# Regrouping the sums of a two-layer transformer's first FFN loop, and one small VectorE operation fewer

**Profile.** How to read it: one execution, slowest core, us unless ns; L and a number is a source line. 1 busy time by engine, 2 the same in 40 slices (tenths; PEclk the granted TensorE clock), 3 DMA queues, 4 the chain that set the end, 5 groups by cost and what they waited for, 6 DMA issues and landing times.

```text
span 518.0 us, 11316 instructions; the slowest of 8 cores (513.4 to 518.0 us)
## 1 busy us (share of the span) xinstructions
PE 438.6 (85%) x4672; PEld 222.8 (43%) x4672; DVE 411.4 (79%) x752; ACT 279.7 (54%) x360; POOL 122.3 (24%) x168
## 2 busy tenths in 40 slices
PE   3878687978858999999999999997477569989996
PEld 2433233333334444444444454456244345445453
DVE  6428987889699999999999974687698796488565
ACT  3433454663467877987779772344376565422011
POOL 4511232648420000000000000614938570000000
PEclk9998577997969999999999999999686796999999
DMA  8962100003201011110110202885200540000000
GB/s 228 287 137 76 32 2 2 3 3 25 67 1 42 4 43 42 43 42 3 43 42 3 63 1 67 245 264 166 60 9 24 164 166 2 3 0 1 1 22 20
DMA packets 28835, 31.71 MB, mean 61 GB/s; under 512 B 12528, under 2 KB 18288, under 8 KB 28528
## 3 DMA queue, kind: packets, MB, share of 16 engines
q1 hardware_dynamic: 27920, 30.39, 21.2%
q10 hardware_dynamic: 864, 0.59, 0.5%
HBM read 26.63 MB, written 0.52 MB: 52 GB/s over the span
## 4 chain that ended last, share of the span: by engine, by line
PE 58%; DVE 24%; issue 5%; DMA 4%; ACT 3%; POOL 3%; SPq 2%; ACTq 2%; DVEq 0%; POOLq 0%
PE turn L1697 11%; PE score L1400 10%; PE score L2237 7%; DVE a_Mx L765 6%; PE turn L989 5%; PE score L1405 4%; PE score L1707 3%; PE score L973 2%; PE score L959 2%; PE turn L1688 2%; DVE dq_unit L1983 2%; PE score L2258 2%; DMA select<-in_own_rows 2%; PE score L945 2%; PE turn L907 2%
## 5 line engine op out<-in xcount | busy, mean ns | idle before, releaser
L1377 ACT ACTIVATE nf_compared<-nf_vn,nf_offset 128x1536 f16<-128x1536 f32 x70 | 106.9, 1570 | 1.6 <-DVE ao L824 1.6
L699 ACT ACTIVATE a_PT<-score 128x1024 f32<-128x1024 f32 (+3 forms) x80 | 64.4, 810 | 62.8 <-PE score L973 43.4
L765 DVE TENSOR_REDUCE a_Mx<-score 128x2 f32<-128x256 f32 (+2 forms) x96 | 79.8, 859 | 19.0 <-PE score L945 18.5
L1367 DVE TENSOR_SCALAR nf_compared<-nf_vn 128x1536 f16<-128x1536 f32 x80 | 75.9, 950 | 0.0
L1400 PE MATMUL score<-nf_compared,nf_diag 64*64 64x512 f16 x800 | 73.4, 393 | 2.5 <-DVE nf_compared L1367 2.5
L973 PE MATMUL score<-a_Qst,a_Kst 50*128 50x256 f16 (+5 forms) x256 | 33.1, 304 | 31.3 <-DVE a_Mx L765 21.3
L1405 PE MATMUL score<-nf_compared,nf_diag 64*64 64x256 f16 x800 | 56.7, 273 | 0.0
L1970 POOL TENSOR_TENSOR nf_compared<-nf_compared,arena 128x256 f32<-128x256 f32 (+1 forms) x10 | 8.0, 830 | 179.3 <-DMA nf_compared<-in_w 179.3
L959 PE MATMUL score<-a_Kst,a_Qst 48*128 48x128 f16 (+2 forms) x192 | 34.6, 367 | 15.0 <-DMA a_Qst<-a_qs 10.2
L611 POOL TENSOR_SCALAR_AFFINE_SELECT a_PT<-a_PT 128x256 f32<-128x256 f32 x64 | 29.7, 481 | 48.3 <-ACT a_PT L699 47.9
L1400 PEld LDWEIGHTS score<-nf_compared,nf_diag 64*64 64x64 f16 x800 | 23.5, 108 | 38.5 <-issue 21.0
(11 more groups left out here) (255 smaller groups left out, 1011.8 us busy)
## 6 DMA issues: line engine op xcount, KB each, us to landing
nf_raw<-in_w SPq DMA_DIRECT2D x22, 256.0 KB, 4.1
dq_unit<-in_w SPq DMA_DIRECT2D x5, 1024.0 KB, 12.5
arena<-in_w SPq DMA_DIRECT2D x1, 2816.0 KB, 20.3
w_raw<-in_wqkv SPq DMA_DIRECT2D x4, 512.0 KB, 8.6
xres<-in_w SPq DMA_DIRECT2D x2, 1024.0 KB, 9.5
ao<-in_w SPq DMA_DIRECT2D x2, 1024.0 KB, 8.2
nf_vn<-in_wqkv SPq DMA_DIRECT2D x4, 384.0 KB, 5.3
nf_compared<-in_w SPq DMA_DIRECT2D x3, 512.0 KB, 7.3
```

The lines of the kernel that those rows point to most:

```text
L699: act.activation(PT[hh][:, :, chunk_at[c]:chunk_at[c] + chunk_n[c]], score[pair_of["T", s, hh, c]][:, :, 0:chunk_n[c]], ACT.Exp, scale=sca ...
L765: dve.tensor_reduce(Mx[:, u, :, e, qt], score[pair_of["S", g, hh, t]][:, :, s_at[qt]:s_at[qt] + KEYS * (qt + 1)], AX.X, ALU.max).then_inc( ...
L1367: dve.tensor_scalar(over[place % len(over)], unit.vn[i % 2][:, :], NF4_BOUNDS[k], first, ALU.is_le if k < ZERO else ALU.is_gt, ALU.mult).t ...
L1377: act.activation(signs[made % len(signs)], unit.vn[i % 2][:, :], ACT.Sign, scale=SIGN_LINES[n][0], bias=self.offset[:, n:n + 1]).then_inc( ...
```

**Timings so far.**

- time, median of 3 (lowest to highest): 520.91 us (520.72 to 521.7)
- the profiled execution: 519.97 us, span of its slowest core (core 1) 518.0 us
- spans of the cores: 513.4 to 518.0 us
- TensorE busy: 438.6 us, 85%
- VectorE busy: 411.4 us, 79%
- ScalarE busy: 279.7 us, 54%
- busy in one stage of the loop, 230.60 to 246.70 us: TensorE 16.10, VectorE 15.60, ScalarE 13.12 us
- mean granted TensorE clock: 0.914 (1.00 in the loop's later stages)

**Reference program.**

```python
def nf4_quant_dequant(w):            # BLOCKSIZE 64, 16 codes
    flat = w.reshape(-1, BLOCKSIZE)
    absmax = jnp.max(jnp.abs(flat), axis=1, keepdims=True)
    normalized = flat / jnp.where(absmax == 0, 1.0, absmax)
    bounds = (NF4_CODE[:-1] + NF4_CODE[1:]) * 0.5
    idx = jnp.searchsorted(bounds, normalized)
    return (NF4_CODE[idx] * absmax).reshape(shape)
dq1, dq2, dq3 = (nf4_quant_dequant(w) for w in (w1, w2, w3))
gate = jnp.einsum('bsd,hd->bsh', x, dq1)      # D = 512, H = 1376
up = jnp.einsum('bsd,hd->bsh', x, dq2)
h = jax.nn.silu(gate) * up
return jnp.einsum('bsh,dh->bsd', h, dq3)
```

**Change tried.** Four edits, all in the first FFN's loop. On TensorE, from stage 3 on, the sums of positions 7 to 9 become one stretch with `down(0)` behind it and `back(i - 1, 1)` directly behind that, and positions 10 to 14 become one stretch with `down(1)` behind it: five stretches of sums in place of seven. On VectorE the last mask of a unit is made ahead of the next unit's normalisation. In `bound` the factor WS0 is folded into the square, so that one operation of 128 x 1 goes, and `qscale` comes from HS / WS0. The count of steps that others wait for falls from 6 to 5.

```diff
--- before.py
+++ after.py
@@ -1230,7 +1230,7 @@
 
 
 
-            LEN, LEN_Q = 3, 6
+            LEN, LEN_Q = 3, 5
             UNIT = 3 * D
 
             def __init__(self, ctx, n):
@@ -1297,7 +1297,7 @@
                 bound = Chain(dve, self.s_q, self.LEN_Q * i)
                 dve.wait_ge(self.s_am, 64 * (i + 1))
                 am = am12o[:, :, :].rearrange("p a b -> p (a b)")
-                bound(dve.tensor_tensor(sq[:, :], am, am, ALU.mult), False)
+                bound(dve.scalar_tensor_tensor(out=sq[:, :], in0=am, scalar=WS0, in1=am, op0=ALU.mult, op1=ALU.mult), False)
                 yield
                 bound.ready()
                 bound(dve.tensor_reduce(qq[:, :], sq[:, :].rearrange("p (a b) -> p a b", a=2), AX.X, ALU.add), False)
@@ -1306,11 +1306,8 @@
                 bound(dve.tensor_scalar(qm[:, 0:1], qq[:, 0:1], qq[:, 1:2], 1e-30, ALU.max, ALU.add), False)
                 yield
                 bound.ready()
-                bound(dve.tensor_scalar(qm[:, 1:2], qm[:, 0:1], WS0, None, ALU.mult), False)
-                yield
-                bound.ready()
-                bound(dve.reciprocal(self.qinv[:, i:i + 1], qm[:, 1:2]), False)
-                bound(dve.tensor_scalar(self.qscale[:, i:i + 1], qm[:, 0:1], HS, None, ALU.mult), False)
+                bound(dve.reciprocal(self.qinv[:, i:i + 1], qm[:, 0:1]), False)
+                bound(dve.tensor_scalar(self.qscale[:, i:i + 1], qm[:, 0:1], HS / WS0, None, ALU.mult), False)
                 yield
 
             def normalise(self, e, i, w3_in):
@@ -1620,9 +1617,9 @@
                             weights_low(i - 1, 0)
                         if older:
                             h_low(i - 2)
+                        mask(7)
                         if i + 1 < HT0:
                             w12_in.normalise(dve, i + 1, w3_in)
-                        mask(7)
                         if old:
                             weights_low(i - 1, 1)
                         some(None)
@@ -1732,15 +1729,13 @@
                         down_back(i - 1)
                         sums(i, range(5, 7))
                         back(i - 1, 0)
-                        sums(i, range(7, 9))
+                        sums(i, range(7, 10))
                         if i >= 3:
                             down(0, [i - 3])
-                        sums(i, range(9, 10))
                         back(i - 1, 1)
-                        sums(i, range(10, 12))
+                        sums(i, range(10, len(STEPS)))
                         if i >= 3:
                             down(1, [i - 3])
-                        sums(i, range(12, len(STEPS)))
 
                     hidden(LAST, 0, GATE(LAST), s_g)
                     hidden(LAST, 1, UP(LAST), s_u)
```

**After the run.** About level: a run takes 0.5% more time than it did.

The changed kernel took 523.87 us (median of 12 runs), the kernel before 521.5 us (12 runs on the same chip). The ratio is 1.005, 95% interval 1.0032 to 1.0068: 2.6 us slower, between 1.7 and 3.5 us. That is slower by more than the 0.2% of the forecast's bound. One run in which half the cores had a much lower granted clock (569.31 us) is left out of the ratio.

The account below looks back on a forecast made before the run. TensorE looked like the bound, stages repeating every 16.1 us, but a ScalarE loop to sign 6 ran nearly as long, with about 0.4 us slack. The terms: 520.9 + 2.2 - 0.4 = 522.7 us, range 520.3 to 524.0.

Parts of the forecast that it names:

- the 0.2% of the forecast's bound: Whole kernel time: a result within 0.2% counted as unchanged, chance 0.15, against 0.17 faster and 0.68 slower.
- A second loop beside the full engine: First FFN's loop: ScalarE, gapless from the down transposes through sign 6, has about 0.4 us slack against TensorE.
- Fewer stretches of sums save 0.4 us a stage of TensorE's work: TensorE, eight stages: two merges save 0.2 us each, but ahead of sign 6's sum, so TensorE only waits there.
- Eight stages at +0.27 us, +2.2 us in all: First FFN's loop: the second down product behind sign 6's sum delays the gate product, lengthening each of eight stages.
- The earlier mask helps only in stages without a down product: VectorE's last mask: stage 2 regains about 0.4 us of TensorE's 1.43 us wait, limited by sign 6.
- The early stages give back 0.4 us: Stages 1 and 2: the earlier mask gives -0.4 us together; stage 1 is alike but held by VectorE.
- The dropped operation falls into slack: VectorE: the operation dropped, 0.14 us, falls into that engine's slack.
- The opposing case, 517.5 us if sign 6 comes early enough: First FFN's loop: all 16 merged stretches pay, 3.3 us, giving 517.5 us; faster had chance 0.17.

**Why the prediction had the cause and the direction, and sized the loss too low.**

**Main cause.** The second down product was put behind the last sum of a unit. It used to run while ScalarE was making the last mark of the unit, sign 6; now TensorE idles 0.72 us for that mark, and then still has the product (0.65 us) ahead of the gate product, behind which, in TensorE's fixed order, stand the next down transposes that start ScalarE's next run of signs. Each steady stage grew from 16.11 to 16.43 us although TensorE's busy time in it fell from 16.11 to 15.71 us. With the rest of the change kept and only this product put back between the sums, a stage took 15.88 us and the kernel 518.31 us, 0.7% less than before (ratio 0.9929, 0.9901 to 0.9957).

**A second loop beside the full engine: held.** The forecast said that TensorE only looks like the bound, and that ScalarE's run from the down transposes to sign 6 has about 0.4 us of slack against it. Before, sign 6 was ready at 246.09 and its sum started at 246.50. TensorE's wait for sign 6 was 0.72 us afterwards, and with sign 4 moved ahead of the wait for those transposes, on ScalarE alone, it fell to 0.40 us and the stage by the same amount to 16.12 us.

**Fewer stretches of sums save 0.4 us a stage of TensorE's work: right sign, too small, and not collected.** TensorE's busy time fell by 0.40 us, but this agrees by accident: 0.08 us of the time before was a hidden wait for the last mask, and 0.17 us of the time after is a modelled end that reaches into the wait for sign 6 (the last matmuls before it are put to 263.17, though a next sum could have started at 263.00). From start to start, against the kernel with only the mask moved, the first merge saves 0.27 us (the same points 2.21 and 1.94 us apart) and the second 0.23 us (2.96 us, and 3.64 us less the 0.91 us that the wait costs), 0.5 us a stage.

Each change between 64-row sums and 128-row work costs some 0.1 us on the way in and again on the way out in these rows: the last sum goes on to a product 0.21 us after its second half began, and to another sum after 0.11 us; a product's last matmul goes on to a sum after 0.30 us (242.54 to 242.84 before), and to transposes after 0.22 us (260.60 to 260.82). The page "TensorEngine Tiling (Array Packing)" of the Trainium skill, section Key Properties, says that a change of tiling mode makes TensorE drain; this trace agrees in that both directions cost time, 0.1 us each. The first merge alone, with the mask early and the small operation gone, does bring time in: 16.03 to 15.88 us.

**Eight stages at +0.27 us, +2.2 us in all: right sign, too small; this is the step that failed.** They took 2.72 us more, 0.34 us each. The forecast's own times gave 0.25 us (the gate product at 247.17 instead of 246.92), which it wrote as 0.27. It let sign 6's sum start 6.69 us after ScalarE's start and leave for the product 0.42 us later; the trace has 6.72 and 0.46 us, and with these 0.25 becomes 0.32 us, what a steady stage grew. A first sum after a wait takes longer from start to start than one in the middle of a run (its second half follows after 0.24 us, not 0.21 us), and the forecast had taken the latter. And it used one steady stage as the model for all: stage 3 grew by 0.43 us, as it pays the entry to 128-row work at both ends (its gate product takes 2.70 us in the chain of waits, the later ones, straight behind the down product, 2.59 us), and stage 10, which had no normalisation ahead of its last mask and so took only 16.03 us before, grew by 0.41 us.

**The earlier mask helps only in stages without a down product: did not hold.** Moved alone, it took 0.09 us off each steady stage (16.12 to 16.03 us), and with the sums regrouped it is worth 0.34 us (16.77 us without it, 16.43 us with it; the dropped operation lies in that difference too, but the regrouped kernel took 16.44 us in stage 10, where no normalisation stands ahead of the mask). The forecast named ScalarE as the one engine close behind TensorE. VectorE's last mask was closer still: it was ready at 246.09, and its sum began at 246.15, 0.05 to 0.07 us later than in an unbroken run.

**The early stages give back 0.4 us: mis-sized the other way.** They gave 0.78 us. The forecast held stage 1 to be bound by VectorE's work and gave it next to nothing, but TensorE's wait at its end was for the last mask itself: stage 1 fell from 22.58 to 21.73 us, 0.6 us of it with the mask moved alone, and ends now on a wait of 0.40 us for sign 6. Stage 2, from which the 0.4 us were to come, gave nothing (+0.07 us): TensorE's first sums came 3.10 us after the gate product's start instead of 2.70 us, behind a gap of 0.34 us that lasted until VectorE had scaled, and at its end TensorE waited 1.10 us for sign 6, where before it had waited 1.43 us for the mask.

**The dropped operation falls into slack: not quite.** In the steady stages it does (VectorE 15.61 to 15.55 us busy in a stage of 16.43 us). In stage 1, where VectorE is late and two of these operations are gone (0.14 us each, as two units have their bound made there), it is worth 0.24 us: 21.97 us with the mask moved alone, 21.73 us with the whole change, and 22.60 us, as before, with TensorE's regrouping alone.

**The sum.** The forecast had +1.8 us on a time of 520.91 us (three runs). Twelve runs put that time at 521.5 us, so the forecast time of 522.7 us is only 1.2 us above it; the times say +2.6 us (1.7 to 3.5), and 523.87 us is at the top of the range of 520.3 to 524.0. The loop's stages add up to +1.93 us in the traces, close to +1.8 us, but by luck: the growth of the eight stages was 0.5 us too small and the gain of the early ones 0.4 us too small, and these nearly cancel. The 0.7 us between traces and times isn't resolved: it is inside the interval, no instruction behind the loop was changed, and from the last gate product to the end the cores of one execution alone differ by 3 to 4 us (194.7 to 197.9 us before, 195.6 to 199.3 after). The loop's sum and the times agree within their intervals in the other kernels too: -2.6 us and -3.7 us with the product put back, +4.96 and +5.3 us with the regrouping alone, -1.04 and -1.7 us with sign 4 moved, -1.05 and -0.8 us with the mask moved alone.

**The opposing case, 517.5 us if sign 6 comes early enough: did not happen,** and moving one sign was not sufficient to make it happen. That kernel took 520.34 us, as ScalarE then waited 0.84 us for the gate weights' transposes and 0.03 us for those of the up weights, and sign 6 followed from there.

**What to carry to other kernels.**

A full engine with no gaps can still share the bound with a loop through another engine; measure the slack of that loop at the point where it returns, here 0.4 us, before moving work, and do it for every engine that feeds the last items, here VectorE too. Measure a full engine from start to start, as its busy time can hold short waits. Work that an engine does while it would otherwise wait is free, and the same work behind the awaited item is paid in full, so a merge that saves changes between 64-row and 128-row work should keep a filler ahead of the last arrival. And when one wait ahead of an idle engine is filled, look for the next wait on the same engine: it takes over after only part of the gain.

**What the runs showed that I had not expected.**

- ScalarE had 2.28 us of idle time ahead of its run, and moving one 1.5 us sign into it moved sign 6 forward by only 0.3 us, since the next inputs of the run came in their own time from TensorE.
- The first sum after a wait is followed by 128-row work 0.46 us after it began, against 0.42 us for the last sum in a run. It is a small number, but it is paid in each of eight stages.
- A busy time of 16.11 us in a stage of 16.11 us held a wait: moving VectorE's last mask alone made both 16.03 us, with the same work on TensorE.
